# A CIN recommendation model: sums by adding transfers, and one more tile product in three passes

## The diff under test

In layer 0 the group of four tiles has three parted tiles where it had two. The first levels of the two summation trees leave VectorE: GpSimd issues four transfers a block that add one part of an SBUF tile to another (128x1024 and 128x512 for `cur1`, 64x1024 and 64x512 for `direct`, all float32), between the gathers of fields 20, 23, 26 and 29; the second of each pair waits for the first. The odd half of layer 1 is rectified by ScalarE into a buffer of its own (`cur1_odd`) rather than rectified and added by VectorE. The last two levels stay on VectorE, at later steps. The perceptron of a pair runs in the odd block rather than the even one, and in the last block at other steps.

```diff
-SPLIT0, SPLIT1 = [2, 0], [2, 2, 3, 2]
+SPLIT0, SPLIT1 = [3, 0], [2, 2, 3, 2]
...
-STEPS = Steps(relu0_odd=1, evacuate_1=None, halve_direct=5, move_dsum=8, join_direct=10, relu1=9, relu0_even=13,
+STEPS = Steps(relu0_odd=1, evacuate_1=None, sum_direct=11, sum_cur1=14, relu1=9, relu0_even=13,
               transpose=16, evacuate=18, own_shift_1=None, l1_even_end=8, next_0=8, next_0_end=12, next_1=20)
+LAST_STEPS = STEPS._replace(sum_cur1=8, sum_direct=10)
-FIRST_STEPS = Steps(relu0_odd=9, evacuate_1=10, halve_direct=13, move_dsum=17, join_direct=20, relu1=12, relu0_even=21,
+FIRST_STEPS = Steps(relu0_odd=9, evacuate_1=10, sum_direct=19, sum_cur1=None, relu1=12, relu0_even=21,
...
+STAGES = 2
+CUR1_AT, DIRECT_AT = [20, 26], [23, 29]
...
+            def add_direct(b, stage):
+                if stage == 0:
+                    pool.wait_ge(cur0_ready, 2 * b + 2)
+                    pool.dma_start(direct[0:HALF, :], direct[HALF:, :], accum_op=ALU.add).then_inc(direct_sums, 16)
+                else:
+                    pool.wait_ge(direct_sums, SUM_SEM * b + 16)
+                    pool.dma_start(direct[0:HALF, 0:512], direct[0:HALF, 512:1024],
+                                   accum_op=ALU.add).then_inc(direct_sums, 16)
+            def add_cur1(b, stage):
+                if stage == 0:
+                    pool.wait_ge(cur1_both, b + 1)
+                    pool.dma_start(cur1_odd[:, :], cur1[:, :], accum_op=ALU.add).then_inc(cur1_sums, 16)
+                else:
+                    pool.wait_ge(cur1_sums, SUM_SEM * b + 16)
+                    pool.dma_start(cur1_odd[:, 0:512], cur1_odd[:, 512:1024],
+                                   accum_op=ALU.add).then_inc(cur1_sums, 16)
+            def sums(b, f):
+                if b >= 1 and f in CUR1_AT:
+                    add_cur1(b - 1, CUR1_AT.index(f))
+                if f in DIRECT_AT:
+                    add_direct(b, DIRECT_AT.index(f))
+            def gather_and_sum(p, b, rows_in):
+                for f in rest:
+                    gather(p, [f], lambda f: rows_in)
+                    sums(b, f)
...
-                gather(1, rest, lambda f: gathered[1])
+                gather_and_sum(1, 2 * g - 2, gathered[1])
...
-                    gather(0, rest, lambda f: gathered[0])
+                    gather_and_sum(0, 2 * g - 1, gathered[0])
+            for b in range(BLOCKS - 3, BLOCKS):
+                for f in rest:
+                    sums(b, f)
...
-            def move_dsum(b):
-                act.wait_ge(direct_summed, b + 1)
-                nc.scalar.activation(dsum_odd, dsum[HALF:, :], ACT.Copy).then_inc(dsum_odd_ready, 1)
-
             def relu1(b):
                 act.wait_ge(used, slab_at(b, steps_of(b).l1_even_end))
                 if not fixed(b, 0):
+                    act.wait_ge(cur1_sums, SUM_SEM * (b - 1) + 16)
+                nc.scalar.activation(cur1[:, :], acc1[:, :], ACT.Relu).then_inc(cur1_even, 1)
+            def relu1_odd(b, end):
+                act.wait_ge(used, end)
+                if not fixed(b, 0):
                     act.wait_ge(feat_a_ready, b)
-                nc.scalar.activation(cur1[:, :], acc1[:, :], ACT.Relu).then_inc(cur1_even, 1)
+                nc.scalar.activation(cur1_odd[:, :], acc1[:, :], ACT.Relu).then_inc(cur1_both, 1)
...
+            def move_dsum(pair):
+                act.wait_ge(direct_summed, 2 * pair + 1)
+                if not fixed(pair, 0):
+                    act.wait_ge(m1_done, pair)
+                nc.scalar.activation(feat_b[0:HALF, 0:PART], dsum, ACT.Copy).then_inc(dsum_moved, 1)
...
+                    if i == 0 and not first:
+                        relu1_odd(b - 1, slab_at(b, -N0))
...
-            def halve_direct(b):
-                dve.wait_ge(cur0_ready, 2 * b + 2)
-                nc.vector.tensor_tensor(direct[:, 0:512], direct[:, 0:512], direct[:, 512:1024],
-                                        ALU.add).then_inc(direct_half, 1)
-
             def quarter_direct(b):
-                dve.wait_ge(direct_half, b + 1)
-                nc.vector.tensor_tensor(direct[:, 0:256], direct[:, 0:256], direct[:, 256:512],
+                dve.wait_ge(direct_sums, SUM_SEM * (b + 1))
+                nc.vector.tensor_tensor(direct[0:HALF, 0:256], direct[0:HALF, 0:256], direct[0:HALF, 256:512],
                                         ALU.add).then_inc(direct_quarter, 1)
-            def sum_direct(b):
+            def sum_direct(b, pair, odd):
                 dve.wait_ge(direct_quarter, b + 1)
-                if not fixed(b, 0):
-                    dve.wait_ge(dsum_odd_ready, b)
-                    dve.wait_ge(feat_b_ready, b)
-                nc.vector.tensor_tensor(dsum[:, :], direct[:, 0:128], direct[:, 128:256],
-                                        ALU.add).then_inc(direct_summed, 1)
-
-            def join_direct(b, at, pairs, odd):
-
-                dve.wait_ge(dsum_odd_ready, b + 1)
-                if not odd and not fixed(pairs, 0):
-                    dve.wait_ge(m1_done, pairs)
-                nc.vector.tensor_tensor(feat_b[0:HALF, at:at + PART], dsum[0:HALF, :], dsum_odd,
-                                        ALU.add).then_inc(feat_b_ready, 1)
-
-            def add_odd(b, end):
-
-                dve.wait_ge(used, end)
-                dve.wait_ge(cur1_even, b + 1)
-                nc.vector.scalar_tensor_tensor(cur1[:, :], acc1[:, :], 0.0, cur1[:, :],
-                                               ALU.max, ALU.add).then_inc(cur1_both, 1)
-
-            def halve_cur1(b):
-                dve.wait_ge(cur1_both, b + 1)
-                nc.vector.tensor_tensor(cur1[:, 0:512], cur1[:, 0:512], cur1[:, 512:1024],
-                                        ALU.add).then_inc(cur1_half, 1)
+                if not fixed(pair, 0):
+                    if odd:
+                        dve.wait_ge(m1_done, pair)
+                    else:
+                        dve.wait_ge(dsum_moved, pair)
+                nc.vector.tensor_tensor(feat_b[0:HALF, PART:] if odd else dsum, direct[0:HALF, 0:128],
+                                        direct[0:HALF, 128:256], ALU.add).then_inc(direct_summed, 1)
             def quarter_cur1(b):
-                dve.wait_ge(cur1_half, b + 1)
-                nc.vector.tensor_tensor(cur1[:, 0:256], cur1[:, 0:256], cur1[:, 256:512],
+                dve.wait_ge(cur1_sums, SUM_SEM * (b + 1))
+                nc.vector.tensor_tensor(cur1_odd[:, 0:256], cur1_odd[:, 0:256], cur1_odd[:, 256:512],
                                         ALU.add).then_inc(cur1_quarter, 1)
-            def sum_cur1(b, at, pairs, odd):
+            def sum_cur1(b, pair, odd):
                 dve.wait_ge(cur1_quarter, b + 1)
-                if not odd and not fixed(pairs, 0):
-                    dve.wait_ge(m1_done, pairs)
-                nc.vector.tensor_tensor(feat_a[:, at:at + PART], cur1[:, 0:128], cur1[:, 128:256],
+                if not odd and not fixed(pair, 0):
+                    dve.wait_ge(m1_done, pair)
+                at = PART if odd else 0
+                nc.vector.tensor_tensor(feat_a[:, at:at + PART], cur1_odd[:, 0:128], cur1_odd[:, 128:256],
...
-                    if not first:
-                        if i == 0:
-                            add_odd(b - 1, slab_at(b, -N0))
-                        if i == 1:
-                            halve_cur1(b - 1)
-                        if i == 2:
-                            quarter_cur1(b - 1)
-                        if i == 3:
-                            sum_cur1(b - 1, PART - at, pair if odd else pair - 1, not odd)
-                    if i == steps.halve_direct:
-                        halve_direct(b)
-                    if i == steps.halve_direct + 1:
+                    if i == steps.sum_direct:
                         quarter_direct(b)
-                    if i == steps.halve_direct + 2:
-                        sum_direct(b)
-                    if i == steps.join_direct:
-                        join_direct(b, at, pair, odd)
+                    if i == steps.sum_direct + 1:
+                        sum_direct(b, pair, odd)
+                    if not first and i == steps.sum_cur1:
+                        quarter_cur1(b - 1)
+                    if not first and i == steps.sum_cur1 + 1:
+                        sum_cur1(b - 1, pair if odd else pair - 1, not odd)
...
-                body(2 * g, g - 1, blocks=2 * g, more_x=g + 1)
-                body(2 * g + 1, more_x=g + 2, odd=True)
-            body(BLOCKS - 2, PAIRS - 2, blocks=BLOCKS - 2)
-            body(BLOCKS - 1, PAIRS - 1, slice(0, PART), blocks=BLOCKS - 1, odd=True)
+                body(2 * g, more_x=g + 1)
+                body(2 * g + 1, g - 1, blocks=2 * g, more_x=g + 2, odd=True)
+            body(BLOCKS - 2)
+            body(BLOCKS - 1, PAIRS - 2, blocks=BLOCKS - 2, odd=True, more_h=False)
+            mlp3(PAIRS - 1, slice(0, PART))
```

(108 more changed lines are left out.)

## The program it belongs to

```python
# e: (2048, 39, 16), gathered from 39 tables by ids
x0 = e; B, F0, D = x0.shape                       # 2048, 39, 16
z0 = jnp.einsum('bid,bjd->bdij', x0, x0).reshape(B, D, F0 * F0)
cur0 = jax.nn.relu(jnp.einsum('bdk,kl->bld', z0, W0))       # 128 channels
next_h, direct0 = jnp.split(cur0, 2, axis=1)                # 64 and 64
z1 = jnp.einsum('bid,bjd->bdij', x0, next_h).reshape(B, D, F0 * 64)
cur1 = jax.nn.relu(jnp.einsum('bdk,kl->bld', z1, W1))       # 128 channels
z = jnp.sum(jnp.concatenate([direct0, cur1], axis=1), axis=-1)
h = jnp.concatenate([z, dense_ctx], axis=1)                 # 208
h = jnp.maximum(h @ W_top1 + b_top1, 0.0)                   # 512
h = jnp.maximum(h @ W_top2 + b_top2, 0.0)                   # 256
y = h @ W_top3
```

## The kernel as it stood

| | before |
|---|---|
| median of 3 executions | 1601.9 us (1599.8 to 1603.58) |
| profiled execution, its span | 1602.04 us, 1600.2 us |
| busy over the span: PE, DVE, ACT, POOL | 1471.0, 1428.4, 485.8, 1013.5 us |
| L614, the add of the odd half, first and last of 15 | 213.3 and 1515.8 us, so a block takes 93.0 us |
| busy in 863.0 to 956.0 us, a block with the perceptron: PE, DVE, POOL | 92.13, 86.53, 68.53 us |
| busy in 956.0 to 1049.1 us, a block without: PE, DVE, POOL | 90.27, 91.61, 70.94 us |
| DMA share and rate in those two stretches | 0.69 and 165 GB/s, 0.71 and 170 GB/s |
| granted TensorE clock in them | 1.00 of full speed |
| chain of work that ended last | PE 67%, DVE 18%, issue 8%, POOL 2%, DMA 2% |

### One profiled run, no edit

One profiled execution on the slowest core, in us unless ns is written; L12 is line 12 of the kernel. 1 busy time (PEld: TensorE's weight loads), 2 busy tenths in 40 slices (PEclk: granted clock), 3 DMA queues, 4 the chain that ended last, 5 costly groups with the idle time before them and its releaser, 6 DMA issues.

```text
span 1600.2 us, 15402 instructions
## 1 busy us (share of the span) xinstructions
PE 1471.0 (92%) x4560; PEld 839.7 (52%) x4560; DVE 1428.4 (89%) x1097; ACT 485.8 (30%) x513; POOL 1013.5 (63%) x642
## 2 busy tenths in 40 slices
PE   0168999999999999999999999999999999999999
PEld 0024555565555555565555655555555655556555
DVE  0247999989999899999999899998999999998996
ACT  0012333333332333233332323333332332333232
POOL 7778888888888778685868868686786830000000
PEclk9989999999999999999999999999999999999999
DMA  3676778967777767776787676767777666775520
GB/s 96 128 160 158 187 174 200 232 138 175 168 170 167 187 169 163 170 166 152 175 188 190 145 169 164 174 162 180 173 166 178 150 162 159 184 191 143 118 59 0
DMA packets 112621, 255.68 MB, mean 160 GB/s; under 512 B 23667, under 2 KB 54108, under 8 KB 112566
## 3 DMA queue, kind: packets, MB, share of 16 engines
q1 hardware_dynamic: 92132, 249.68, 63.6%
q0 software_dynamic: 20416, 5.43, 3.8%
q10 hardware_dynamic: 18, 0.01, 0.0%
HBM read 236.40 MB, written 18.62 MB: 159 GB/s over the span
## 4 chain that ended last, share of the span: by engine, by line
PE 67%; DVE 18%; issue 8%; POOL 2%; DMA 2%; SPq 1%; ACT 0%; DVEq 0%; POOLq 0%; ACTq 0%
PE acc L762 39%; DVE prod L548 9%; PE acc L772 9%; PE acc L768 8%; PE acc L769 8%; DVE low L568 6%; POOL emb L370 2%; PE ps_m L796 2%; DMA shift_x<-x_dram 1%; DVE cur L614 1%; PE ps_m L788 1%; PE ps_m L786 1%; SPq L247 1%; DVE cur L619 1%; PE ps_m L803 0%
## 5 line engine op out<-in xcount | busy, mean ns | idle before, releaser
L370 POOL DMA_INDIRECT emb<-in_tbl,ids_now x624 | 1005.0, 1611 | 282.4 <-issue 187.2
L762 PE MATMUL acc<-prod,w_sb 128*128 128x512 f32 (+1 forms) x2056 | 941.7, 596 | 33.9 <-DVE prod L558 18.9
L548 DVE TENSOR_TENSOR prod<-tile_x,tile_h 128x1280 f32<-128x1280 f32 x512 | 739.0, 1490 | 59.9 <-PE acc L772 32.8
L485 ACT ACTIVATE high<-prod 128x1024 fp32r<-128x1024 f32 (+1 forms) x318 | 363.7, 1144 | 934.7 <-PE acc L772 673.6
L762 PEld LDWEIGHTS acc<-prod,w_sb 128*128 128x128 f32 (+1 forms) x2056 | 389.1, 190 | 406.4 <-issue 365.7
L568 DVE TENSOR_TENSOR low<-prod,high 128x1024 fp32r<-128x1024 f32 (+1 forms) x318 | 423.4, 1332 | 1.5 <-ACT high L485 1.5
L768 PE MATMUL acc<-high,w_high 128*128 128x512 f32 (+1 forms) x700 | 403.7, 577 | 0.0
L542 DVE TENSOR_TENSOR prod<-shift_x 117x1536 f32<-117x1536 f32 x127 | 256.8, 2023 | 30.6 <-PE acc L772 27.4
L769 PE MATMUL acc<-high,w_low 128*128 128x512 f32 (+1 forms) x700 | 275.7, 394 | 0.0
L772 PE MATMUL acc<-low,w_high 128*128 128x512 f32 (+1 forms) x700 | 221.7, 405 | 39.0 <-DVE low L568 38.3
L768 PEld LDWEIGHTS acc<-high,w_high 128*128 128x128 f32 (+1 forms) x700 | 132.1, 189 | 93.0 <-issue 71.5
(11 more groups left out here) (50 smaller groups left out, 208.0 us busy)
## 6 DMA issues: line engine op xcount, KB each, us to landing
tile_x<-x_dram SPq DMA_DIRECT2D x160, 512.0 KB, 9.3
shift_x<-x_dram SPq DMA_DIRECT2D x480, 156.0 KB
tile_h<-h_dram SPq DMA_DIRECT2D x128, 512.0 KB, 7.6
emb<-in_tbl,ids_now POOLq DMA_INDIRECT x624, 2.4
h_dram<-next_h SPq DMA_DIRECT2D x32, 256.0 KB, 4.9
x_dram<-emb_t SPq DMA_DIRECT2D x30, 256.0 KB, 2.5
x_dram<-emb_t SPq DMA_DIRECT2D x32, 56.0 KB, 2.1
w_sb<-in_w SPq DMA_DIRECT2D x1, 704.0 KB, 7.8
```

The costliest lines, as they stand in the source:

```text
L370: nc.gpsimd.indirect_dma_start(out=emb[:, p, f * DIM:(f + 1) * DIM], out_offset=None, in_=tables[f], in_offset=bass.IndirectOffsetOnAxis(a ...
L485: nc.scalar.activation(high[0:rows, part, 0:slab.split, :], prod[0:rows, slot, tiles, :], ACT.Copy).then_inc(high_made, 1)
L548: last = nc.vector.tensor_tensor(prod[:, slot, :, piece:piece + PIECE], tiles[:, :, cols], h[:, u:u + 1, cols].broadcast_to([PART, XT, PIE ...
L762: last = nc.tensor.matmul(acc, w, prod[0:rows, slot, c, :], start=slab.first and c == 0, stop=slab.last and not slab.split and c == many - 1)
```

## A guess before measuring

The prediction took TensorE's work to bound the kernel, VectorE close behind. Saving 10 us of TensorE work and 5 us of its waits, less 1 us of tail, makes 14 us: 1588 us, between 1570 and 1609.

## Measured

Slower: a run takes 16.7% more time than it did.

The changed kernel takes 1870.6 us (median of 4, 1858.2 to 1875.4) against 1600.9 us before: a ratio of 1.167, 95% interval 1.161 to 1.173. It is 270 us slower; the profiled execution has a span of 1873.6 us against 1600.2.

What follows compares the result with a forecast made beforehand.

Steps and rivals of the forecast that it cites:

- GpSimd idles up to 12.9 us once a block; four issues of 1 to 2 us fit in that.: GpSimd, waiting for transposes to free its buffer: room for four transfers, if each pair's first lands before the second is due.
- The strongest way to the other side: Adding transfers of 10 us or more stall GpSimd's gathers, 2 us lost a block, 1622 us; chance of slower 0.19.
- TensorE's work sets the end: Steady blocks of 93.0 us: TensorE sets the end, VectorE close behind; one more parted tile in 62 slabs saves 10.3 us.
- The row of 0.46 us: TensorE matmul timing, read as two passes of a parted tile, so three take 0.69 us against 0.86 for a whole tile.
- VectorE loses 2.9 us a block and gains 2.1: VectorE drops adds and halvings but has four longer subtractions: 0.75 us less a block, 11 us in all.
- some of TensorE's waits come back: TensorE waited 14.6 us for VectorE in 800 us; a fraction was expected back, some 5 us over the span.
- 14 us in all: Whole kernel: total expected saving, 10 us of TensorE work plus 5 of its waits, less 1 for the tail.
- The tail gets about 1 us longer.: End of the kernel: the moved end of the perceptron adds about 1 us.

## Review

### Why the prediction was wrong

The main cause. GpSimd's row of gathers became the pace of the kernel. From the fourth set of 39 gathers on, one gather in each set took 23 to 46 us, mostly about 45 (13 of them, 560 us in all), because it did not get through while VectorE issued instructions back to back; 12 of the 13 ended 0.82 us after VectorE's first gap. With the adding transfers standing in that row, in order with the gathers, every block had to wait for a set of about 114 us (69 us of ordinary work and the 45), where a block took 93. The measure of it: waits at eleven places of a block in VectorE's stream, most of them pauses of 0.12 us, and nothing else, brought the changed kernel from 1870.6 to 1673.5 us, and its twelve block periods from the second on to within 3.5 us of the kernel before. Memsets at the same places, which leave VectorE no pause, gave nothing back (1889.5 us). One gather that had begun to be shut out there came free, after 15.06 us, at the first added pause, one of 0.03 us. The extra parted tile is not needed for the loss: without it the changed kernel took 1857.2 us in its one execution.

Point by point:

- "GpSimd idles up to 12.9 us once a block; four issues of 1 to 2 us fit in that." This is the step that failed. The issues themselves cost about 1 us each, as sized. The room was not what bound: the step took the length of the gathers as fixed. The row of before already held one of 12.0 or 14.6 us in each set from the ninth on, directly behind that idle time, and it ended 0.82 us after a gap of VectorE. With the extra parted tile alone, and no adding transfer, such gathers were already 45.2 us, in every second set.
- Why the gather grew. VectorE needs the transfers of `direct` in the middle of a block. They come late, VectorE stands for some 20 us, and then runs for 44.8 us without a gap. Such stretches are not new: the kernel before has them of up to 46.3 us, and with the parted tile alone they reach 91.0 us. But the shut-out gather of before began 29 to 30 us into its stretch and so lasted 12.0 or 14.6 us, and that of the changed kernel began within 1 us of the restart and lasted nearly all of it. It then makes the next transfers late. Moving the transfers nine gathers earlier gained 14 us at the start and left the block period at 111.1 us in the mean, against 112.3 (1845.0 us in all), so their place in the set was not the cause.
- "The strongest way to the other side": slow transfers, each 10 us or more, would hold GpSimd and lose 2 us a block, 1622 us. The side was right, the mechanism and the size were not. The transfers landed after 4.4 to 9.3 us in the median, GpSimd waited 19.7 us in all for the first of a pair, and the loss was 270 us.
- "TensorE's work sets the end", and the extra parted tile takes 10.3 us off the path (62 tiles at 0.17 us). This step failed too. The extra parted tile alone made the kernel slower, 1610.3 us (ratio 1.0050, 1.0032 to 1.0068). TensorE's work fell by 0.8 us in two blocks and VectorE's rose by 4.1, and in the block without the perceptron VectorE was busy for 91.07 of 91.3 us. TensorE is first only in the blocks with the perceptron. (The row of 0.46 us that the 0.69 us for a parted tile came from is the last pass of two tiles, not two passes of one; for one pass that comes to the same 0.23 us.)
- "VectorE loses 2.9 us a block and gains 2.1, and some of TensorE's waits come back, 14 us in all", which is 0.9 us for each of 16 blocks. The last two block periods, when the gathers were over, took 183.0 us against 185.8, 1.4 us a block. That the number is near is in part luck: with two parted tiles instead of three the same two periods took 182.2 us, so the saving came from the moved sums or the moved perceptron, which were not run apart, and the parted tile took some of it away. In the steady blocks even less was to be had: with the same added waits in both kernels, two blocks took 187.2 us in the changed one and 187.4 in the one before.
- Not in the prediction: the start. The first sum of `direct` was bound to GpSimd's fourth set of gathers and landed at 218 us, where VectorE had begun it at 157.8; VectorE waited 38.4 us and the first block ended 39.7 us later.
- "The tail gets about 1 us longer." From the last block mark (layer 1's odd accumulator handled, 15 times in each kernel) to the end it is 89.8 us against 84.4, so 5 us; this was not taken apart.

The Trainium skill, in "SBUF — State Buffer", section "Who interferes with whom", says that VectorE and GpSimd share a pair of ports under an exclusive lock, and that transfers issued from GpSimd can be starved in making their descriptors. The trace agrees that VectorE holds GpSimd's gathers up: all 198 of over 1.2 us in the changed kernel end 0.81 to 0.93 us after the end of a VectorE instruction. The same page, in "Summary: rules for kernel authors", has the second of the two to issue blocked until the first finishes. The gathers of up to 3 us fit that; the long ones lasted over some 30 VectorE instructions (33 in the 44 us from 870.16 to 914.4), and the measurement decides. The first section also says that a VectorE instruction with at most one SBUF input, outside the two-port modes, does not contend; with a memset at eleven places of a block in VectorE's stream the gathers of 45 us stayed, so such an instruction between two others did not open the way.

What stays open: why one gather of a set is shut out while others pass, in 1.1 to 2.5 us, in stretches where VectorE shows no gap either (20 gathers between 915 and 953 us of the changed kernel). All long gathers began in a stretch that ran on without a gap, those of the changed kernel within 1 us of VectorE's restart, but the nine of before began 4 to 30 us after the last gap, and the five of 45.2 us with the parted tile alone 46.6 us after it. Six long gathers of all runs came free with no gap at all. What resource is held was not shown, only that pauses keep the long gathers away.

### What to carry to other kernels

Before work goes to GpSimd's queue, look at the longest of its instructions, not the mean, and lay them beside VectorE's: one that lasts through many of VectorE's instructions and ends a fixed time after its first gap is being shut out. Its length is what is left of VectorE's stretch without a gap, so it can grow when the timing shifts or when VectorE gets fuller, as here from 14.6 to 45 us. Results that the busiest engine needs within a block should not stand in order behind such instructions. Where that can't be helped, a few deliberate pauses of 0.1 us in VectorE's stream cost 0.6% in the kernel before and gave back 197 of 270 us in the changed one.

### What the runs showed of the hardware

A gather issued by GpSimd took 0.94 to 3 us in most cases and up to 45.6 us when shut out, where VectorE ran without a gap. The gathers of over 1.2 us end 0.81 to 0.93 us after the end of a VectorE instruction, all 254 in the kernel before and all 198 in the changed one. Over all eight traces there are 71 gathers longer than 8 us; 61 of them end 0.81 to 0.86 us after the start of a VectorE gap of 0.08 us or more, four more 0.82 us after one of 0.004 to 0.06 us, and six come free where VectorE shows no gap. Pauses of 0.12 us, made by VectorE waiting for its own last instruction, kept the long gathers away in both kernels, and one pause of 0.03 us let one go on. Memsets of 0.17 us at the same places did not. The adding transfers of 512, 256, 256 and 128 KB within SBUF landed 9.3, 8.4, 6.8 and 4.4 us after their issue in the median, with the DMA engines at 0.62 to 0.78 of their time in the blocks that had them, and cost GpSimd about 1 us each.
